# New queue orders for the first attention block, and other matmuls ahead of the values' at the start of a unit

**Trace summary.** The page is one execution under the profiler, slowest core; times in us unless marked ns, Lnnn a source line. Parts: engine busy times, 40 slices in busy tenths (PEclk is TensorE's granted clock), DMA queues, the critical chain, the costliest instruction groups (busy, mean ns, idle before and its releaser), DMA issues.

```text
span 2016.8 us, 42689 instructions; the slowest of 8 cores (2006.3 to 2016.8 us)
## 1 busy us (share of the span) xinstructions
PE 1838.1 (91%) x16095; PEld 865.3 (43%) x16196; DVE 1128.0 (56%) x1738; ACT 1404.4 (70%) x1471; POOL 136.8 (7%) x118
## 2 busy tenths in 40 slices
PE   2778876799999999999999999999999999999999
PEld 1444442344444444444444444444444444444444
DVE  7988755644356554554456545545555535444562
ACT  2798884667777777777767777777777777776231
POOL 3523100000001000000001000100000000000000
PEclk9988997889999999999999999999999999999999
DMA  9999997432241223432332233132343232223332
GB/s 300 269 325 320 306 305 217 157 74 48 69 107 61 59 48 80 110 95 48 79 110 85 55 65 84 64 93 48 74 116 95 48 79 53 54 48 76 84 75 65
DMA packets 236456, 229.50 MB, mean 114 GB/s; under 512 B 204384, under 2 KB 204640, under 8 KB 228192
## 3 DMA queue, kind: packets, MB, share of 16 engines
q1 hardware_dynamic: 236256, 226.76, 41.1%
HBM read 139.70 MB, written 36.70 MB: 87 GB/s over the span
## 4 chain that ended last, share of the span: by engine, by line
PE 63%; ACT 10%; DVE 9%; issue 8%; DMA 7%; SPq 1%; POOL 0%; DVEq 0%; ACTq 0%; POOLq 0%
PE PA L834 16%; PE PA L848 12%; PE PS L727 10%; PE PV L743 9%; ACT P L891 6%; PE PA L821 4%; PE PA L799 4%; ACT H L899 2%; PE PS L848 2%; ACT L877 2%; PE PS L834 2%; DMA W<-w1t 1%; DMA scr_wo<-W 1%; DMA HT<-w2t 1%; DMA scr_x<-HT 1%
## 5 line engine op out<-in xcount | busy, mean ns | idle before, releaser
L891 ACT ACTIVATE P<-PS,s_nbnd 128x1024 bf16<-128x1024 f32 x1024 | 1079.6, 1113 | 345.8 <-PE PS L727 344.4
L834 PE MATMUL PA<-W,YB 128*128 128x512 fp8e4 x1808 | 463.4, 384 | 5.8 <-DVE H L1231 3.9
L848 PE MATMUL PA<-W,HT 128*128 128x512 fp8e4 x1792 | 436.6, 380 | 0.0
L727 PE MATMUL PS<-QB,K 64*128 64x512 bf16 x2048 | 341.1, 389 | 74.1 <-ACT P L891 70.4
L743 PEld LDWEIGHTS PV<-V,P 128*128 128x128 bf16 x8192 | 320.8, 99 | 159.7 <-issue 62.3
L743 PE MATMUL PV<-V,P 128*128 128x65 bf16 x8192 | 351.3, 195 | 16.1 <-DVE AO L1070 14.8
L1231 DVE TENSOR_SCALAR H<-PA,s_c 128x512 f32<-128x512 f32 x216 | 161.5, 750 | 299.4 <-PE PA L834 299.4
L848 PEld LDWEIGHTS PA<-W,HT 128*128 128x128 bf16 x1792 | 153.5, 98 | 198.7 <-issue 54.9
L834 PEld LDWEIGHTS PA<-W,YB 128*128 128x128 bf16 x1808 | 148.3, 98 | 207.7 <-issue 88.0
L727 PEld LDWEIGHTS PS<-QB,K 64*128 64x128 bf16 x2048 | 73.7, 94 | 295.7 <-issue 289.9
L1043 POOL TENSOR_TENSOR XQ<-XS 128x1024 f32<-128x1024 f32 x32 | 67.5, 2110 | 1248.0 <-DVE XS L1162 1216.7
(11 more groups left out here) (170 smaller groups left out, 1280.7 us busy)
## 6 DMA issues: line engine op xcount, KB each, us to landing
X<-x SPq DMA_DIRECT2D x52, 512.0 KB, 5.3
W<-w1t SPq DMA_DIRECT2D x18, 1024.0 KB, 18.3
W<-w2t SPq DMA_DIRECT2D x16, 1024.0 KB, 18.2
y<-X SPq DMA_DIRECT2D x32, 512.0 KB, 3.0
WR<-scr_wo SPq DMA_DIRECT2D x7, 2048.0 KB, 8.0
WR<-scr_wq SPq DMA_DIRECT2D x6, 2048.0 KB, 10.2
H<-w1t SPq DMA_DIRECT2D x8, 1024.0 KB, 20.6
scr_ao<-AO SPq DMA_DIRECT2D x8, 1024.0 KB, 6.8
```

What stands on the lines that cost most here:

```text
L727: ins = q.matmul(out=PS[:, i % 2, 512 * r:512 * r + 512], lhsT=K[64 * r:64 * r + 64, s, pr, 128 * kt:128 * kt + 128], rhs=QBc[p % 2][64 * ...
L834: ins = q.matmul(out=o, lhsT=YT[:, c], rhs=W1[:, c, 512 * n:512 * n + 512], start=(c == 0), stop=(c == 7))
L848: ins = q.matmul(out=o, lhsT=HTc[T >= DIRECT and T % 2][:, c], rhs=W2[:, c, 512 * h:512 * h + 512], start=(c == 0), stop=(c == 31))
L891: q.activation(out=P[:, i % 4], in_=PS[:, i % 2], func=AF.Exp, bias=nbnd[:, 0:1], scale=0.125).then_inc(sems["EXP"], 1)
```

**Starting point.**

| | us |
|---|---|
| median of 3 runs | 2015.61 (2014.72 to 2018.76) |
| profiled execution, its own time | 2018.68 |
| its span on the slowest core | 2016.8 |
| spans of the 8 cores | 2006.3 to 2016.8 |
| TensorE busy | 1838.1 (91%) |
| ScalarE busy | 1404.4 (70%) |
| VectorE busy | 1128.0 (56%) |
| exponentials, 1024 of 1113 ns | 1079.6 |

**Computes.**

```python
x = L0_attn_x                                   # (16, 2048, 1024) f32
x = x + _L0_attn_ref(_layernorm(x), ...)        # 16 heads of 64, 4 groups of keys and values
x = x + _L0_ffn_ref(_layernorm(x), w1, w2)      # 4096 hidden, bitlinear (weights -1, 0, 1 times a scale)

# attention
xn = _layernorm(x, ln_scale, ln_bias)
q = (xn @ Wq) ...; k, v = jnp.split(xn @ Wkv, 2, axis=-1) ...
q = _layernorm(q, ...); k = _layernorm(k, ...)
attn = softmax(einsum('bghqd,bgkd->bghqk', qg, k) * scale)
out = einsum('bghqk,bgkd->bghqd', attn, v) ...; return out @ Wout

# feed-forward
h = gelu(bitlinear(x, w1), approximate=False)
return bitlinear(h, w2)
```

**Patch.** The five lists of the start have a new order, and some jobs stand on another engine: four of the weight sums WA leave ScalarE's list for VectorE's. In SP's list the x tiles 0 to 3 come first, then the constants and Wkv (SG0, SG1), x tiles 4 to 7, Wq (SG2 to SG5), and x tiles 8 to 15 in a row. TensorE has the whole of the second block of transposes ahead of the first queries, and starts the scores among the keys' matmuls of tiles 10 to 15. In the loop of the later blocks, the first iteration after a unit's end (k % 8 == 1) puts its whole share of other matmuls ahead of the values' instead of half. The diff, with the long lists cut at "..." and SP's lists whole:

```diff
--- before.py
+++ after.py
@@ -43,58 +43,59 @@
     "pe": """
-        XT0.0 XT0.1 XT0.2 XT0.3 KV0 KV1 KV2 Q0.0 KV3 Q0.1 XT1.0 Q1.0 XT1.1 Q1.1 XT1.2 XT1.3 KV4 Q2.0 KV5 Q2.1
-        KV6 Q3.0 XT2.0 KV7 XT2.1 Q3.1 XT2.2 QT0 XT2.3 KT0 QT1 KV8 QT2 KV9 KT1 KV10 XT3.0 KV11 XT3.1 QT3 XT3.2
-        XT3.3 S S S PV S PV S PV KV12 S KV13 S KV14 KT2 S PV PV KV15 S PV S PV XT4.0 PV XT4.1 S PV XT4.2 S PV
-        PV XT4.3 KT3 PV KV16 S KV17 S PV S KV18 S PV KV19 S PV S PV S PV XT5.0 S PV XT5.1 S PV S PV S PV S PV
-        S PV XT5.2 XT5.3 S PV S PV S PV S PV KV20 S PV S PV KV21 S PV S PV KV22 S PV S KV23 S XT6.0 S PV
-        XT6.1 PV PV S PV S PV S PV XT6.2 S PV XT6.3 S PV KT4 WS1 S PV S PV S PV S PV KV24 S PV KV25 S PV KV26
...
+        XT0.0 XT0.1 XT0.2 XT0.3 KV0 KV1 KV2 KV3 XT1.0 XT1.1 XT1.2 XT1.3 Q0.0 Q0.1 Q1.0 Q1.1 XT2.0 XT2.1 XT2.2
+        XT2.3 Q2.0 QT0 Q2.1 KV4 Q3.0 KV5 Q3.1 KV6 QT1 KV7 KT0 XT3.0 XT3.1 XT3.2 QT2 XT3.3 KV8 QT3 KV9 KT1
+        KV10 S KV11 S S PV KV12 S KV13 KT2 S PV S KV14 S KV15 PV S PV XT4.0 PV XT4.1 PV S PV XT4.2 S PV XT4.3
+        S PV KV16 KT3 S PV PV KV17 S PV S KV18 S PV KV19 S PV S PV S PV S S XT5.0 PV S PV XT5.1 S PV PV S PV
+        S PV S PV S PV XT5.2 XT5.3 S PV KT4 S PV KV20 S PV S PV KV21 S PV KV22 S PV S PV KV23 S PV S WS1 S S
+        XT6.0 PV S PV PV PV S PV S PV S PV S PV XT6.1 XT6.2 S PV XT6.3 S PV KT5 KV24 S PV S PV KV25 S PV S PV
...
     """,
     "act": """
-        BNA0 RX0 XN0 XN3 XN1 XTE0.0 XTE0.1 XTE0.3 KVE0 WOC0 KVE2 RX1 QE0.0 XN6 KVE3 WOC1 WOC2 XTE1.1 RQ0
-        QE1.1 RK0 WA1.0 KVE4 WA1.1 RQ1 KVE5 RX2 QE2.1 XN10 KVE6 QE3.0 WOC3 XTE2.1 QE3.1 RQ2 XTE2.3 WA1.6 RQ3
-        WA1.3 RK1 RX3 KVE8 XN15 KVE9 WA1.4 KVE10 KVE11 XTE3.1 XTE3.2 EXP EXP EXP RK2 EXP EXP KVE12 EXP RX4
-        EXP XN18 KVE14 EXP XN17 KVE15 EXP XTE4.0 EXP RK3 EXP XTE4.2 EXP WA1.12 KVE16 EXP KVE17 EXP RX5 EXP
...
+        RX0 BNA0 XN2 XTE0.0 XTE0.1 XTE0.2 KVE0 KVE1 KVE2 RX1 KVE3 XN6 XN5 XN7 XTE1.0 XTE1.1 XTE1.2 QE0.0 RX2
+        QE0.1 XN10 QE1.0 XN8 RQ0 XTE2.0 XTE2.2 XTE2.3 RQ1 RK0 WOC0 WOC1 RX3 QE3.0 RQ2 KVE5 XN12 WOC2 KVE7 RQ3
+        XTE3.0 RK1 XTE3.3 WA1.0 WA1.1 WOC3 KVE9 KVE10 WA1.2 EXP RX4 RK2 EXP XN16 EXP XN18 EXP KVE13 EXP WA1.6
+        EXP WA1.4 EXP XTE4.0 EXP RK3 EXP XTE4.3 EXP RX5 EXP KVE16 EXP WA1.11 EXP XN20 EXP KVE18 EXP KVE19 EXP
...
     """,
     "dve": """
-        BN0 BND0 WKC0 BN1 WKC1 BN2 WQM0 BN3 BNE0 WQM1 NM0 BN4 XN2 WQM2 BN5 XTE0.2 WQM3 BN6 KVE1 BN7 KRD0 KRD1
-        NM1 XN7 XN5 KRD2 BN8 QE0.1 XTE1.0 KRD3 QE1.0 QRD0 BN9 XTE1.2 XTE1.3 QN0 BN10 QRD1 KRD4 QE2.0 BN11 QN1
-        NM2 KRD5 XN8 XN11 BN12 XTE2.0 QRD2 KVE7 BN13 XTE2.2 QN2 QRD3 BN14 KRD6 QTE0 KRD7 KTE0 QN3 BN15 QTE1
-        NM3 XN13 XN12 QTE2 BN16 KRD8 KTE1 XTE3.0 KRD9 BN17 QTE3 XTE3.3 KRD10 WA1.7 KRD11 BN18 WA1.2 BN19
...
+        BN0 BN1 BN2 BN3 BND0 NM0 WKC0 BNE0 WKC1 BN4 XTE0.3 BN5 BN6 WQM0 BN7 WQM1 NM1 WQM2 XN4 WQM3 BN8 XTE1.3
+        BN9 KRD0 BN10 KRD1 BN11 KRD2 BN12 NM2 BN13 QRD0 QE1.1 BN14 QN0 XTE2.1 QRD1 KRD3 QE2.0 QN1 QE2.1 BN15
+        KVE4 QTE0 QRD2 NM3 KRD4 XN15 XN13 QE3.1 KRD5 QN2 KVE6 QRD3 KRD6 QTE1 KRD7 QN3 XTE3.2 XTE3.1 QTE2 KTE0
+        BN16 BN17 KVE8 QTE3 KRD8 KTE1 KRD9 BN18 BN19 KVE11 KRD10 BN20 KRD11 BN21 NM4 BN22 XN17 KVE12 WA1.5
...
     """,
     "pool": """
-        ONES0 WQC0 WQC1 WQC2 WQC3 KSQ0 KSQ1 KSQ2 XN4 KSQ3 QSQ0 QSQ1 KN0 KN1 KN2 KN3 KSQ4 KSQ5 XN9 QSQ2 KSQ6
-        KSQ7 QSQ3 KN4 KN5 KN6 KN7 XN14 KSQ8 KSQ9 KSQ10 KSQ11 KN8 KN9 KN10 KN11 KSQ12 KSQ13 XN19 KSQ14 XN16
...
+        ONES0 XN3 XN0 XN1 KSQ0 KSQ1 WQC0 WQC1 WQC2 WQC3 KSQ2 KSQ3 QSQ0 XN9 XN11 QSQ1 KN0 KN1 KN2 QSQ2 KSQ4
+        KN3 XN14 KSQ5 QSQ3 KSQ6 KSQ7 KN4 KN5 KN6 KN7 KSQ8 KSQ9 KSQ10 KSQ11 KN8 KN9 XN19 KN10 KN11 KSQ12 KSQ13
...
     """,
     "sp": """
-        LK0 CONST0 SG0 LK1 SG1 LK2 SG2 LK3 SG3 LK4 SG4 LK5 SG5 LK6 SG6 LK7 SG7 LK8 SG8 LK9 SG10 LK10 SG11
-        LK11 SPL1 LK12 SG9 LK13 SG16 LK14 SG13 LK15 SPL2 LK16 SG14 LK17 SG17 LK18 SG12 LK19 SG15 LK20 SG19
-        LK21 SG22 LK22 SG23 LK23 SG20 LK24 SG21 LK25 SG18 LK26 SPL3 LK27 SG28 SG25 SG26 SG29 SG24 SG27 LK28
-        SPL4 LK29 SG31 LK30 SG34 LK31 SG35 SG32 SG30 SG33 SPL5 SG40 SG39 SG37 SG38 SG41 SG36 WOS0 LXT1 SPL6
-        SG48 SG49 SG50 SG51 SG52 SG53 SG54 WQS0 SG55 SG56 SG57 SPL7 WRO0 SH1 SH7 SH0 SH3 SH2
+        LK0 LK1 LK2 LK3 CONST0 SG0 SG1 LK4 LK5 LK6 LK7 SG2 SG3 SG4 SG5 LK8 LK9 LK10 LK11 LK12 LK13 LK14 LK15
+        SPL1 SG6 LK16 LK17 SG7 SPL2 LK18 SG8 LK19 SG10 SG11 SG9 LK20 LK21 LK22 SG12 SG15 SG13 SG16 SG14 SG17
+        LK23 LK24 LK25 SG18 SG21 SG19 SG22 SG20 SG23 LK26 SPL3 LK27 SG24 SG27 SG25 SG28 SG26 SG29 LK28 SPL4
+        LK29 LK30 SG35 SG33 SG30 SG31 SG34 SG32 LK31 SG41 SG36 SG39 SG40 SG37 SG38 WOS0 SPL5 SPL6 SG48 SG49
+        SG50 SG51 SG52 LXT1 SG53 SG54 WQS0 SG55 SG56 SG57 SPL7 SH7 WRO0 SH1 SH2 SH0 SH3
     """,
@@ -350,7 +351,7 @@
                 refill(stream)
                 stream += 1
             granted += base + (bonus if gelu and p < NB else 0.0)
-            mid = spent if k == 0 else (spent + granted) / 2
+            mid = spent if k == 0 else granted if k % 8 == 1 else (spent + granted) / 2
             last = k == 63
             if p < NB:
                 i = 128 * p + 2 * k
```

More of the change, by code:

```diff
@@ L56 @@
-        S PV QT7 S PV S PV S PV S PV S PV S PV S PV S PV S PV S PV S PV S PV S PV S PV S PV S PV S PV S PV S
+        XT0.0 XT0.1 XT0.2 XT0.3 KV0 KV1 KV2 KV3 XT1.0 XT1.1 XT1.2 XT1.3 Q0.0 Q0.1 Q1.0 Q1.1 XT2.0 XT2.1 XT2.2
+        XT2.3 Q2.0 QT0 Q2.1 KV4 Q3.0 KV5 Q3.1 KV6 QT1 KV7 KT0 XT3.0 XT3.1 XT3.2 QT2 XT3.3 KV8 QT3 KV9 KT1
+        KV10 S KV11 S S PV KV12 S KV13 KT2 S PV S KV14 S KV15 PV S PV XT4.0 PV XT4.1 PV S PV XT4.2 S PV XT4.3
+        S PV KV16 KT3 S PV PV KV17 S PV S KV18 S PV KV19 S PV S PV S PV S S XT5.0 PV S PV XT5.1 S PV PV S PV
@@ new lines @@
+        S PV S PV S PV XT5.2 XT5.3 S PV KT4 S PV KV20 S PV S PV KV21 S PV KV22 S PV S PV KV23 S PV S WS1 S S
+        XT6.0 PV S PV PV PV S PV S PV S PV S PV XT6.1 XT6.2 S PV XT6.3 S PV KT5 KV24 S PV S PV KV25 S PV S PV
+        KV26 S PV S PV KV27 S PV S PV S PV S PV S PV S PV KT6 S PV S PV S PV S PV S PV S PV S PV S PV S PV S
+        PV S PV S PV S PV S PV S PV S PV S PV S PV WS0 S PV S PV XT7.0 S PV XT7.1 S PV S PV S PV S PV S PV
+        XT7.2 XT7.3 S PV KV28 S PV S PV KV29 S PV S PV KV30 S PV S PV KV31 S PV S PV S PV S PV S PV S PV Q4.0
@@ L57 @@
+        S PV S PV Q4.1 S PV S Q5.0 S PV S PV Q5.1 S PV S PV KT7 S PV Q6.0 S PV S PV Q6.1 S PV S PV Q7.0 S PV
+        S PV Q7.1 S PV S PV QT4 S PV PV S PV S S PV PV QT5 S PV S PV S PV QT6 S PV QT7 S PV S PV S PV S PV S
         PV S PV S PV S PV
@@ L59 @@
     "act": """
-        BNA0 RX0 XN0 XN3 XN1 XTE0.0 XTE0.1 XTE0.3 KVE0 WOC0 KVE2 RX1 QE0.0 XN6 KVE3 WOC1 WOC2 XTE1.1 RQ0
-        QE1.1 RK0 WA1.0 KVE4 WA1.1 RQ1 KVE5 RX2 QE2.1 XN10 KVE6 QE3.0 WOC3 XTE2.1 QE3.1 RQ2 XTE2.3 WA1.6 RQ3
-        WA1.3 RK1 RX3 KVE8 XN15 KVE9 WA1.4 KVE10 KVE11 XTE3.1 XTE3.2 EXP EXP EXP RK2 EXP EXP KVE12 EXP RX4
-        EXP XN18 KVE14 EXP XN17 KVE15 EXP XTE4.0 EXP RK3 EXP XTE4.2 EXP WA1.12 KVE16 EXP KVE17 EXP RX5 EXP
-        KVE18 EXP XN23 EXP WA1.11 EXP EXP EXP EXP EXP EXP XTE5.0 EXP XTE5.2 EXP RX6 EXP RK4 EXP XN27 EXP EXP
@@ L65 @@
[L65 to L69, removed]
@@ L70 @@
-        EXP EXP EXP EXP EXP EXP EXP EXP EXP EXP EXP EXP EXP EXP EXP
+        RX0 BNA0 XN2 XTE0.0 XTE0.1 XTE0.2 KVE0 KVE1 KVE2 RX1 KVE3 XN6 XN5 XN7 XTE1.0 XTE1.1 XTE1.2 QE0.0 RX2
+        QE0.1 XN10 QE1.0 XN8 RQ0 XTE2.0 XTE2.2 XTE2.3 RQ1 RK0 WOC0 WOC1 RX3 QE3.0 RQ2 KVE5 XN12 WOC2 KVE7 RQ3
+        XTE3.0 RK1 XTE3.3 WA1.0 WA1.1 WOC3 KVE9 KVE10 WA1.2 EXP RX4 RK2 EXP XN16 EXP XN18 EXP KVE13 EXP WA1.6
+        EXP WA1.4 EXP XTE4.0 EXP RK3 EXP XTE4.3 EXP RX5 EXP KVE16 EXP WA1.11 EXP XN20 EXP KVE18 EXP KVE19 EXP
@@ new lines @@
+        EXP EXP EXP EXP EXP EXP EXP EXP RK4 EXP XTE5.2 EXP RX6 EXP EXP XN25 EXP KVE20 EXP KVE21 EXP KVE22 EXP
+        EXP KVE23 EXP EXP EXP EXP EXP EXP EXP RK5 EXP EXP XTE6.2 EXP EXP WA0.9 EXP EXP KVE25 EXP EXP KVE26
+        EXP EXP KVE27 EXP EXP RK6 EXP EXP EXP EXP EXP EXP RX7 EXP EXP XN30 EXP EXP EXP EXP EXP EXP EXP EXP
+        EXP EXP EXP EXP EXP EXP EXP EXP EXP EXP EXP EXP XTE7.1 EXP XTE7.3 EXP EXP KVE28 EXP EXP KVE29 EXP EXP
+        KVE30 EXP EXP KVE31 EXP EXP EXP RK7 EXP EXP EXP QE4.0 EXP EXP QE4.1 EXP EXP QE5.0 EXP EXP RQ4 EXP EXP
@@ L71 @@
+        EXP RQ5 EXP EXP QE6.1 EXP EXP QE7.0 EXP RQ6 EXP EXP EXP EXP EXP RQ7 EXP EXP EXP EXP EXP EXP EXP EXP
+        EXP EXP EXP EXP EXP EXP
     """,
     "dve": """
-        BN0 BND0 WKC0 BN1 WKC1 BN2 WQM0 BN3 BNE0 WQM1 NM0 BN4 XN2 WQM2 BN5 XTE0.2 WQM3 BN6 KVE1 BN7 KRD0 KRD1
-        NM1 XN7 XN5 KRD2 BN8 QE0.1 XTE1.0 KRD3 QE1.0 QRD0 BN9 XTE1.2 XTE1.3 QN0 BN10 QRD1 KRD4 QE2.0 BN11 QN1
-        NM2 KRD5 XN8 XN11 BN12 XTE2.0 QRD2 KVE7 BN13 XTE2.2 QN2 QRD3 BN14 KRD6 QTE0 KRD7 KTE0 QN3 BN15 QTE1
-        NM3 XN13 XN12 QTE2 BN16 KRD8 KTE1 XTE3.0 KRD9 BN17 QTE3 XTE3.3 KRD10 WA1.7 KRD11 BN18 WA1.2 BN19
@@ L77 @@
[L77 to L81, removed]
@@ L82 @@
```

(27 more changed lines are left out.)

**Predicted.** The prediction took transfers, then ScalarE, to bound the first block, and in later blocks counted TensorE's waits for VectorE as lost; 2015.6 - 9 (orders) - 4 (rule) gave about 2003 us, between 1986 and 2020.

**After the run.** The edit hardly moved the run time (-0.48%).

The changed kernel takes 2006.68 us (median of 5 runs), the kernel before 2014.72 us beside it: a ratio of 0.9952, 95% interval 0.9940 to 0.9964, or 9.7 us less (the two medians differ by 8.0). One of the five executions of the changed kernel took 2179.78 us, with the cores of one die at a lower clock, and the ratios here leave such executions out. The profiled execution took 2001.21 us, its span on the slowest core is 1999.6 us; the profiled execution of before took 2018.68 us.

The account below looks back on a forecast made before the run.

Parts of the forecast that it names:

- its two terms: First block: new orders, 9 us less; steady blocks: other matmuls ahead of a unit's first values' matmuls, 4 us less.
- the wait for the division as lost time: Steady blocks: a unit's first values' matmuls wait for VectorE to empty their bank, nine visible waits, 10.7 us.
- the exponentials have room: Steady blocks: scores and exponentials keep their order, and ScalarE has room there; no size given.
- The rule's size: Steady blocks: other matmuls put ahead of the values' fill about half of the 10.7 us of waits, 4 us.
- The orders' size: First block: x tiles ahead of 3 MB of weights, so first transposes and first exponential start about 9 us sooner.
- four weight sums fewer on ScalarE: First block: ScalarE bounds it after the start; four sums moved to VectorE help move its end, within the 9 us.
- The way to the other side: First block: x tiles 8 to 15 wait for buffers, idling transfers some 15 us; about 2026 us; slower had chance 0.24.

**Why the total was right and its two terms were not.**

The prediction was 2003 us, 13 us less than before: 9 us less from the new orders of the first block, and 4 us less from the other matmuls that are put ahead of the values' at a unit's start. That the total came near is luck, as one term was too large and the other too small.

**The cause of the gain.** The change takes 9.7 us off (ratio 0.9952, 0.9940 to 0.9964). With the new rule for the later blocks alone, on the old orders, the kernel is at 0.9956 (0.9941 to 0.9972), 8.9 us off; with the new orders alone at 0.9989 (0.9968 to 1.0010), 2.2 us and not told apart from nothing. In the mean of the 8 cores' spans, which scatters less than the slowest core, the rule alone takes off 10.8 us and the orders alone 4.7 (the whole change has no such figure, as the cores of the kernel before were not recorded beside it). So the rule is the main cause, and the orders are a smaller one. At a unit's start the rule puts the whole share of other matmuls ahead of the values', while VectorE divides the unit before and so empties their bank. TensorE's waits of the values for this division went from 10.7 us in nine waits to 2.4 us in one, on every core, and the blocks between the second and the seventh store from 219.7 to 218.7 us each. The same rule in the middle of a unit, where no division is under way, left the waits at 10.7 us, the blocks at 219.7 us and the time at 0.9997 (0.9977 to 1.0016). So it is the hidden division, not a better mixture of matmuls.

**What bounds the later blocks.** The prediction took TensorE as the bound there and the wait for the division as lost time, and said that the exponentials have room; that held. TensorE's wait of the scores for ScalarE stayed near 31 us in both kernels (31.1 before and 30.8 after, mean of the cores). The Trainium skill's page Perfetto Trace Analysis (Optimization Strategy) says that the same gap again and again on the engine that should be full can mean that there is no buffer for the next tile. This trace agrees: there was a gap of 1.3 us in each of five blocks, while the values' only accumulator was still to be emptied.

**The rule's size was taken too small.** The prediction's step was that the matmuls put ahead fill about half of the 10.7 us, 4 us. Eight of the nine waits were 1.3 us or less, and the half share that is moved was as long as such a wait: where TensorE had been idle for 1.30 us it now runs four matmuls, 1.02 us in all, and waits for 0.33. So 8.3 of the 10.7 us went, not half, and with the rule alone the kernel took 8.9 us less, not 4. In the traces with the rule alone the last block's store came 10.8 us sooner in the mean of the cores; 6.8 us of it lie between the second and the last store, 2.9 between the first and the second, and 1.1 ahead of the first, where the rule does nothing yet and two profiles merely differ.

**The orders' size was taken too large.** The prediction said 9 us: x tiles first, so the first exponential about 9 us sooner, so the first block's end as much. Two steps of this failed. The first: TensorE did begin 17 us sooner (19.5 against 36.5 us), but the first exponential came at 101.1 us against 101.7. Of the 17.7 us (mean of the cores) 11.0 went into longer waits of TensorE ahead of its first scores, above all, on core 4, for the second block's x (6.6 us), for the transposed x (5.9), for the keys (3.9) and for Wq (3.8); 3.0 went into about the same number of matmuls taking longer, at a granted clock of 0.88 in the first 100 us (0.98 before); and 3.2 were lost on ScalarE, where the new list puts a weight sum that waits for its transfer right ahead of the first exponential. The first scores came 3.7 us sooner, the first exponential 0.6. With the lead put alone into the old orders (the first four x tiles and their statistics first) TensorE began 14.2 us sooner and the first exponential only 3.1 us, and the time went to 0.9972 (0.9949 to 0.9996).

The second: the first block did end 8.6 us sooner in the trace (store at 296.7 against 305.3 us), but between the first exponential and its end, not ahead of it, and only a part of that is in the timings. The prediction counted four weight sums fewer on ScalarE; of the sums behind the first exponential only two are gone (six before, four after). With four more of them there the store moved to 302.1 us, so ScalarE's load is part of what sets this end, as the prediction had it; yet the time stayed at 0.9946 (0.9929 to 0.9963). By an estimate from that run, 5.4 us at the store for 8.5 us of sums, the two sums fewer (4.2 us) are worth about 2.7 of the 8.6 us.

**The way to the other side.** The prediction feared that x tiles 8 to 15, asked for in a row and each waiting for a free buffer, would idle the transfers. It was real, if smaller than the 15 us feared: from 40 to 60 us the transfers were busy for 0.75 of the time (0.96 before), from 60 to 80 us for 0.76 (0.80 before), which is about 5 us of full transfers. The leading x tiles kept it small. With the old head in front of the new list, each of the first six x tiles followed by a weight piece, they were busy for only 0.24 from 40 to 60 us, the first exponential came at 113.5 us, the first store at 310.5 us, and the time was at 0.9997: all that the rule gives was lost again. So the x tiles first are needed by the new orders more than they are a gain by themselves.

**What stays open.** How much of the first block's 8 us the kernel's time keeps. With the orders alone, 1.8 of the 8.3 us go into a longer wait of TensorE for the first attention output to be read back (12.4 us against 10.6); 6.4 are still there at the last store of the profiled execution, 4.7 in the mean of the cores' spans over the timed executions, and 2.2 in the slowest core's time, between 6.5 less and 2.0 more. The change as a whole is only 0.8 us better than the rule alone, which isn't resolved. Which of the many moved jobs shortened the stretch between the first exponential and the block's end was tried for ScalarE's sums alone; about 6 of the 8.6 us have no cause shown.

**What to carry to other kernels.**

Where an accumulator has to be emptied before its next use, put independent matmuls between its last use and its next one, at that place; elsewhere they brought nothing here. Small waits that come back in every block (10.7 us in nine) were worth more here than a wait at the start that became 17 us shorter. An earlier first instruction is worth only what is left of it at the first instruction of the engine that bounds the stage: follow it through the trace to there before counting it, and look at what stands ahead of that instruction in its own engine's list. And a right total can hide two wrong terms: time the parts of a change apart.

**What the runs showed of the hardware.**

The waits of the values for the division from 380 to 1700 us are the same to 0.1 us on all 8 cores (10.7 before, 2.4 after, 10.1 with the orders alone), though the cores' spans differ by up to 11.3 us. Four loads that waited for their buffers, and were issued at 56.2 instead of 45.0 us, took the transfers from 0.75 to 0.24 of a 20 us stretch, as the later transfers stood behind them in the one list that issues them all. About 330 matmuls of TensorE ahead of the first scores took 54.2 us instead of 51.2 when the waits among them grew from 12.8 to 23.8 us, with a granted clock of 0.88 instead of 0.98 in the first 100 us.
